# A two-layer gated cross-attention block: first batch's keys first, int8 conversion spread over the turns, context normalised on ScalarE

## The diff under test

It reorders the loads and the prologue so that batch 0's masks, context and key weights come first, forms the key, query and value biases separately, moves the int8 conversion out of the prologue, the last turn and the drain into turns 0 to 6 in 18 pieces instead of 12 (six at the end of turn 0, then two per turn), normalises the contexts of batches 2 to 7 on ScalarE (M) with scale and shift from VectorE, and cuts VectorE's first weight step W0 into W0 and W3. It also puts `keep_clock` fillers into the prologue and takes one from each turn.

```diff
-    ("qh R S0 S1 K1 qm S2 V0 S3 kh V1 S4 V2 N0 T0 T1 S5 T2 T3 S6 PV0 PV1 S7 km T4 T5 S8 PV2 PV3 N1 T6 T7 S9 PV4 PV5 W0 "
-     "S10 T8 T9 S11 PV6 PV7 N2 S12 T10 T11 S13 PV8 PV9 S14 N3 PV10 PV11 E S15 W1 X0 X1 D W2 QX A G Q K0 OUT C"),
+    ("qh R S0 S1 K1 qm S2 V0 S3 kh V1 S4 V2 N0 T0 T1 S5 N1 km T2 T3 S6 PV0 PV1 S7 W0 T4 T5 S8 PV2 PV3 M0 W3 T6 T7 S9 PV4 PV5 M1 "
+     "S10 T8 T9 S11 PV6 PV7 M2 S12 I T10 T11 S13 PV8 PV9 S14 PV10 PV11 E S15 X0 X1 D C QX W1 W2 J A G Q K0 OUT"),
...
-FIRST = "X0 X1 K0 K1 QX kh Q qh R1 V0 km V1 qm V2"
+FIRST = "X0 X1 K0 K1 kh QX km Q qh qm R1 V0 V1 V2"
-LAST_TURN = "S15 W1 D W2 A G OUT NK0 NK1 I8 I9"
+LAST_TURN = "S15 D W1 W2 A G OUT NK0 NK1"
 DRAIN = (
-    "T0 T1 NV0 T2 T3 I10 PV0 PV1 nkh NV1 T4 T5 I11 PV2 PV3 NV2 WT0 T6 T7 PV4 PV5 nkm WT1 T8 T9 WT2 PV6 PV7 TV WT3 T10 T11 PV8 PV9 "
+    "T0 T1 NV0 T2 T3 PV0 PV1 nkh NV1 T4 T5 PV2 PV3 NV2 WT0 T6 T7 PV4 PV5 nkm WT1 T8 T9 WT2 PV6 PV7 TV WT3 T10 T11 PV8 PV9 "
...
-I_EARLY = 8
-WAITS_FILLED = {"A": 3, "OUT": 2, "S": 3}
+WAITS_FILLED = {"A": 3, "OUT": 2, "S": 2}
+FIRST_FILLED = {"w": 9, "ctx": 4, "X1": 2, "K0": 2, "K1": 2}
...
+        if name in ("I", "J"):
+            if turn == 0 and name == "J":
+                yield from (("I", piece, 0) for piece in range(INT8_FIRST))
+            elif 0 < turn < NB - 1:
+                yield "I", INT8_FIRST + 2 * (turn - 1) + (name == "J"), 0
+            continue
...
+            for t, n in ((m_int, "mask0"), (m_bytes, "mask1")):
+                sp.dma_start(t, a[n]).then_inc(masks_loaded, 16)
+            sp.dma_start(craw[0][0:KP, :], a["ctx_n"][0]).then_inc(craw_loaded[0], 16)
             for t, n in ((graw[:, :], "scal"), (vecs, "vecs")):
                 sp.dma_start(t, a[n]).then_inc(small_loaded, 16)
-            sp.dma_start(craw[0][0:KP, :], a["ctx_n"][0]).then_inc(craw_loaded[0], 16)
             sp.dma_start(x[:, 0:2, :], a["x"][:, 0:2, :]).then_inc(x_loaded, 16)
...
-            sp.dma_start(x[:, 2:NB, :], a["x"][:, 2:NB, :]).then_inc(tokens_and_projection_loaded, 16)
-            for n in range(1, NBUF):
-                sp.dma_start(craw[n][0:KP, :], a["ctx_n"][n]).then_inc(craw_loaded[n], 16)
...
-            for n in range(NBUF):
-                load_keep(0, n)
+            load_keep(0, 0)
             sp.wait_ge(one_stored, 32)
             for i in range(2):
                 constant_rows(0, i)
+            sp.dma_start(w_raw[:, :, 2 * D:4 * D], a["w_attn0"][:, :, 2 * D:4 * D]).then_inc(rest_loaded, 16)
+            sp.dma_start(craw[1][0:KP, :], a["ctx_n"][1]).then_inc(craw_loaded[1], 16)
+            sp.dma_start(mqk_bytes, a["maskqk"]).then_inc(rest_loaded, 16)
+            sp.dma_start(x[:, 2:NB, :], a["x"][:, 2:NB, :]).then_inc(tokens_and_projection_loaded, 16)
+            load_keep(0, 1)
+            load_keep(0, 2)
+            sp.dma_start(craw[2][0:KP, :], a["ctx_n"][2]).then_inc(craw_loaded[2], 16)
...
-            for n in range(3):
-                sp.dma_start(wT1[n][:, :], a[f"ffn0_{n}"]).then_inc(ffn_w_loaded[0], 16)
             sp.wait_ge(const_rows[0], 64)
             place_fill(s, 0)
             store_keys(s, 0)
             store_queries(s, 0)
             place_keys(s, 0)
             place_queries(s, 0)
+            for n in range(3):
+                sp.dma_start(wT1[n][:, :], a[f"ffn0_{n}"]).then_inc(ffn_w_loaded[0], 16)
...
+            def normalise_context(n, c):
+
+                i = n % NBUF
+                act.wait_ge(scale_ready, n - 1)
+                act.activation(craw[i][0:KP, c * D:(c + 1) * D], craw[i][0:KP, c * D:(c + 1) * D], ACT.Identity,
+                               scale=c_r[:, c:c + 1], bias=c_shift[:, c:c + 1]).then_inc(attn[0]["ctx_normed"], 1)
...
+                    mask_rows()
                     context_moments(0)
-                    mask_rows()
-                    for k in range(1, 1 + KC):
-                        normalise(0, k)
+                    normalise_first_context(0)
...
-                    biases()
+                    key_bias()
                     keys(0, 0, 0)
                     keys(0, 1, 0)
+                    query_bias()
...
-                    quantise_int8(0)
-                    quantise_int8(1)
                     keys(0, 0, 1)
-                    for piece in range(2, I_EARLY):
-                        quantise_int8(piece)
```

More of the change, by code:

```diff
@@ L74 @@
 )
+INT8_PARTS = 6
+INT8_FIRST = 6
 NORM = {"x01": 2, "x_rest": 4, "first_1": 13, "rest_1": 14}
 TAIL_NORM = (11, 15)
-I_EARLY = 8
-WAITS_FILLED = {"A": 3, "OUT": 2, "S": 3}
+WAITS_FILLED = {"A": 3, "OUT": 2, "S": 2}
+FIRST_FILLED = {"w": 9, "ctx": 4, "X1": 2, "K0": 2, "K1": 2}
 LN_EXP_SET, SILU_SET = 6, 18
 LAG = {"T": -1, "PV": -1, "E": -1, "D": -1, "G": -1, "OUT": -1, "S": 0, "A": 0, "W": 0, "I": 0, "TV": 0, "TS": 0, "WT": 0, "C": 3, "R": 2, "R1": 1, "XR": 0,
-       "K1": 1, "V": 1, "kh": 1, "km": 1, "qh": 1, "qm": 1, "N": 2, "X": 2, "QX": 2, "Q": 2, "K0": 2,
+       "K1": 1, "V": 1, "kh": 1, "km": 1, "qh": 1, "qm": 1, "N": 2, "M": 2, "X": 2, "QX": 2, "Q": 2, "K0": 2,
        "NK": 0, "NV": 0, "nkh": 0, "nkm": 0}
@@ L117, in turn_items @@
             continue
-        if kind in ("T", "PV", "E", "D", "G", "OUT", "S", "A", "K", "V", "kh", "km", "qh", "qm", "N", "C", "R", "X", "QX", "Q") and not 0 <= n < NB:
+        if kind in ("T", "PV", "E", "D", "G", "OUT", "S", "A", "K", "V", "kh", "km", "qh", "qm", "N", "M", "C", "R", "X", "QX", "Q") and not 0 <= n < NB:
             continue
@@ L170, in build_program @@
         c_nt = sb("c_nt", [KP, KC])
+        c_shift = sb("c_shift", [KP, KC])
         eps_col = sb("eps_col", [128, 1])
@@ L302, in build_program @@
         gexp_ready, var_ready, std_ready = sem("gexp_ready"), sem("var_ready"), sem("std_ready")
+        scale_ready, rest_loaded = sem("scale_ready"), sem("rest_loaded")
         w0_scaled, bias_mm, bias_ready = sem("w0_scaled"), sem("bias_mm"), sem("bias_ready")
@@ L333, in _ @@
         def _(sp):
+            for t, n in ((m_int, "mask0"), (m_bytes, "mask1")):
+                sp.dma_start(t, a[n]).then_inc(masks_loaded, 16)
+            sp.dma_start(craw[0][0:KP, :], a["ctx_n"][0]).then_inc(craw_loaded[0], 16)
             for t, n in ((graw[:, :], "scal"), (vecs, "vecs")):
                 sp.dma_start(t, a[n]).then_inc(small_loaded, 16)
-            sp.dma_start(craw[0][0:KP, :], a["ctx_n"][0]).then_inc(craw_loaded[0], 16)
             sp.dma_start(x[:, 0:2, :], a["x"][:, 0:2, :]).then_inc(x_loaded, 16)
-            for t, n in ((m_int, "mask0"), (m_bytes, "mask1"), (mqk_bytes, "maskqk")):
-                sp.dma_start(t, a[n]).then_inc(masks_loaded, 16)
             sp.wait_ge(one_row, 2)
@@ L602, in _ @@
         def _(act):
-            for lo in (0, 2 * D):
-                act.dma_start(w_raw[:, :, lo:lo + 2 * D], a["w_attn0"][:, :, lo:lo + 2 * D]).then_inc(w_raw_loaded, 16)
+            act.dma_start(w_raw[:, :, 0:2 * D], a["w_attn0"][:, :, 0:2 * D]).then_inc(w_raw_loaded, 16)
             def root(number, dst, var, **offset):
@@ L640, in _ @@
             context_deviations(0)
-            act.wait_ge(w_raw_loaded, 32)
+            act.wait_ge(w_raw_loaded, 16)
             scale_weights(w_k, 2, D)
@@ L661, in prep_step @@
                     if n == 0 and l == 0:
-                        act.wait_ge(bias_ready, 1)
+                        act.wait_ge(bias_ready, 2)
                     act.wait_ge(s["q_mm"], n + 1)
@@ L698, in attention @@
                         first_deviations(NORM["x_rest"], 2, NB)
-                    elif l == 0 and n == 0 and kind == "QX":
+                    elif l == 0 and n == 0 and kind == "K" and k == 0:
                         first_deviations(NORM["x01"], 0, 2)
@@ L702, in attention @@
                     elif l == 0 and n == 0 and kind == "V" and k == 0:
+                        act.wait_ge(rest_loaded, 32)
                         scale_weights(w_v, 2, 2 * D)
@@ L709, in attention @@
                             context_deviations(n)
+                        elif kind == "M":
+                            normalise_context(n, k)
                         elif kind == "TS":
@@ L851, in mask_rows @@
             def mask_rows():
-                dve.wait_ge(masks_loaded, 48)
+                dve.wait_ge(masks_loaded, 32)
                 chain(dve.tensor_scalar(m_keep, m_int, 0.0, None, ALU.not_equal))
@@ L859, in mask_rows, with query_mask @@
                 last.then_inc(mask_rows_ready, 1)
+            def query_mask():
+                dve.wait_ge(rest_loaded, 32)
                 dve.tensor_scalar(maskqk[:, :], mqk_bytes.bitcast(U8)[:, 0:SK], 0.0, -INF, ALU.not_equal, ALU.mult)
@@ L866, in gate_factors, with key_bias, query_bias, value_bias @@
                 chain(dve.reciprocal(gates[:, 4:6], gates[:, 4:6]))
-            def biases():
+            def key_bias():
                 dve.wait_ge(bias_mm, 1)
-                dve.tensor_scalar(b_q[0][:, :], banks[0][:, 0:HALF], float(HD) ** -0.5, None, ALU.mult)
```

(79 more changed lines are left out.)

## The program it belongs to

```python
# B=8 batches, 112 tokens, 375 context rows, width 256, 16 heads of 16
def layer0_attention(x, ctx):                       # float32
    xn, cn = layer_norm(x)*g_x + b_x, layer_norm(ctx)*g_kv + b_kv
    q, (k, v) = xn @ w_q, split(cn @ w_kv)
    a = softmax(where(mask == 0, -1e9, q @ k.T * 16**-0.5))
    return (a @ v) @ w_proj + b_proj
def layer0_ffn(z):                                  # int8 fake quantisation
    s_w = max|w| per row / 127;  w_q = clip(round(w / s_w), -128, 127) * s_w
    h = silu(quant(z) @ gate.T) * (quant(z) @ up.T)
    return quant(h) @ down.T
x = x + tanh(g_xattn[0]) * layer0_attention(x, ctx)
x = x + tanh(g_ffn[0]) * layer0_ffn(norm(x))
# layer 1: attention over the raw context, then an FFN whose weights and
# activations are quantised to FP4 in blocks of 16
x = x + tanh(g_xattn[1]) * layer1_attention(x, ctx)
x = x + tanh(g_ffn[1]) * layer1_ffn(norm(x))
```

## Baseline

| | before |
|---|---|
| median of 3 runs | 620.89 us |
| profiled execution: time, span | 626.07 us, 624.0 us |
| mean granted TensorE clock | 0.902 |
| busy: PE, DVE, ACT, POOL | 495.9, 395.4, 245.1, 131.8 us |
| chain that ended last | PE 46%, DVE 24%, issue 22%, ACT 4%, DMA 2% |

### One profiled run, no edit

The page is one execution under the profiler, slowest core; times in us unless marked ns, Lnnn a source line. Parts: engine busy times, 40 slices in busy tenths (PEclk is TensorE's granted clock), DMA queues, the critical chain, the costliest instruction groups (busy, mean ns, idle before and its releaser), DMA issues.

```text
span 624.0 us, 10674 instructions
## 1 busy us (share of the span) xinstructions
PE 495.9 (79%) x3980; PEld 336.3 (54%) x3996; DVE 395.4 (63%) x1205; ACT 245.1 (39%) x534; POOL 131.8 (21%) x147
## 2 busy tenths in 40 slices
PE   0884749888998979928547799999999887779884
PEld 0562436665666646714434466666667454455663
DVE  2369536877867645787976255555555464688972
ACT  2151216546546523514722155355354243222221
POOL 2021201353553531400012012112112000022110
PEclk9996669999989985968978699999999898889997
DMA  6567756366445270130023663663552300000000
GB/s 177 127 190 196 212 97 137 105 129 126 112 83 133 72 170 2 46 74 2 0 46 102 116 134 84 139 135 94 104 127 71 76 3 1 0 9 15 8 16 15
DMA packets 42342, 54.36 MB, mean 87 GB/s; under 512 B 19068, under 2 KB 35260, under 8 KB 40718
## 3 DMA queue, kind: packets, MB, share of 16 engines
q1 hardware_dynamic: 41746, 52.63, 36.5%
q10 hardware_dynamic: 544, 1.05, 0.6%
HBM read 40.53 MB, written 12.95 MB: 86 GB/s over the span
## 4 chain that ended last, share of the span: by engine, by line
PE 46%; DVE 24%; issue 22%; ACT 4%; DMA 2%; POOL 1%; SPq 0%; POOLq 0%; ACTq 0%; DVEq 0%
PE psum L1332 8%; PE psum L1572 4%; PE psum L1370 4%; PE psum L1388 4%; PE psum L1349 4%; DVE arena L960 3%; PE psum L1401 3%; PE psum L1315 3%; PE psum L1589 3%; PE psum L1441 3%; DVE arena L964 2%; PE psum L1434 2%; DMA arena<-in_ctx_n 2%; PE psum L1293 1%; DVE arena L934 1%
## 5 line engine op out<-in xcount | busy, mean ns | idle before, releaser
L715 ACT ACTIVATE arena<-psum 125x448 f32<-125x448 f32 x192 | 94.1, 541 | 60.8 <-PE psum L1388 59.1
L1370 PE MATMUL psum<-arena 99*112 99x375 bf16 (+1 forms) x256 | 89.9, 367 | 35.0 <-issue 18.4
L964 DVE CUSTOM_DVE_ANT_0 arena<-psum,maskqk 112x375 bf16<-112x375 f32 x128 | 68.4, 545 | 49.2 <-issue 48.5
L960 DVE TENSOR_REDUCE arena<-psum 112x1 f32<-112x375 f32 x128 | 65.9, 541 | 32.0 <-PE psum L1370 31.2
L509 POOL TENSOR_TENSOR arena<-arena 128x750 f32<-128x750 f32 (+1 forms) x32 | 34.1, 1064 | 241.8 <-ACT arena L686 241.8
L1388 PEld LDWEIGHTS psum<-arena 102*125 102x125 bf16 x768 | 69.1, 145 | 14.1 <-ACT arena L715 3.5
L1388 PE MATMUL psum<-arena 102*125 102x112 bf16 x768 | 72.2, 228 | 1.7 <-ACT arena L715 1.7
L1370 PEld LDWEIGHTS psum<-arena 99*112 99x112 bf16 (+1 forms) x256 | 34.4, 137 | 66.2 <-issue 34.5
L1332 PE MATMUL psum<-arena,w_k 128*128 128x375 f32 x128 | 57.5, 580 | 1.9 <-DVE arena L934 1.9
L1401 PE MATMUL psum<-arena 125*32 125x112 f32 x1536 | 58.9, 273 | 0.0
L1349 PE MATMUL psum<-w_v,arena 128*125 128x256 f32 x192 | 54.7, 412 | 1.0 <-ACT w_v L633 0.6
(11 more groups left out here) (191 smaller groups left out, 744.9 us busy)
## 6 DMA issues: line engine op xcount, KB each, us to landing
k_scr<-arena SPq DMA_DIRECT2D x48, 187.5 KB, 2.7
arena<-k_scr SPq DMA_DIRECT2D x16, 562.5 KB, 6.2
arena<-k_scr SPq DMA_DIRECT2D x16, 375.0 KB, 7.8
arena<-in_ctx_n SPq DMA_DIRECT2D x8, 375.0 KB
arena<-k_scr SPq DMA_DIRECT2D x16, 187.5 KB, 9.0
arena<-in_ctx_T SPq DMA_DIRECT2D x8, 375.0 KB, 4.2
q_scr<-arena SPq DMA_DIRECT2D x48, 56.0 KB, 2.5
arena<-q_scr SPq DMA_DIRECT2D x16, 168.0 KB, 3.2
```

The source lines that it names most:

```text
L715: act.activation(pr[k % NP], t_bank[k % 2][0:KP, 0:GROUP * SQ], ACT.Exp).then_inc(s["p_ready"], 1)
L960: dve.tensor_reduce(nmax[:, k:k + 1], s_bank[at_bank][0:SQ, 0:SK], AX.X, ALU.max, negate=True).then_inc(s["nmax_ready"], 1)
L964: dve.tensor_tensor_reduce(masked[at_bank], s_bank[at_bank][0:SQ, 0:SK], maskqk[:, :], 1.0, -2 * INF, ALU.add, ALU.max, accum_out=nmax[:, ...
L1370: pe.matmul(s_bank[at % NS][0:SQ, 0:SK], qx[i][0:rows, k, :], kx[i][0:rows, k, :], start=True, stop=True).then_inc(s["s_mm"], 1)
```

## On the chip

New time over old: 0.971, so faster.

The changed kernel took 605.35 us (median of 4 runs, 603.02 to 605.65) against 623.19 us (4 runs, 620.41 to 625.65) on the same chip: a ratio of 0.971, 95% interval 0.967 to 0.975. The profiled execution took 605.35 us, span 603.6 us, against 626.07 and 624.0 us; that of the kernel before lies just above its four runs, so the spans differ by more (20.4 us) than the medians (17.8 us). In the ratios of the first four experiments, three slow runs of the kernel before (627.14 to 630.49 us) are left out.

The account below looks back on a forecast made before the run. Up to turn 1 nothing computes at full rate, as the start waits for data. 18 us before turn 1, 4 in the turns and 2 in last turn and drain: 24 off 620.9, about 597 us, 8 in 10 between 586 and 609.

Parts of the forecast that it names:

- 18 before turn 1: Start to turn 1: earlier context, less bias work and no conversion ahead of the maxima start turn 1 near 68, 18 us earlier.
- 4 in the turns: Later turns: normalisation off VectorE and the cut weight step, against two int8 pieces, save 0.6 us per turn, 4 in all.
- 2 in the last turn and the drain: Last turn and drain: they lose four int8 conversion pieces, saving 2 us.
- first scores would start near 40 us: Prologue: first keys about 9 us earlier, low keys about 15, so first scores near 40 instead of 55.00.
- 2 of 20 us: Turn 0 ends about 20 us earlier, but feed-forward weights queue ahead of turn 1's rows, so turn 1 gains 18.
- the way to slower that I had named: Weight lump holds turn 1 at its old start, int8 pieces lie open, 11 us: about 632 us; slower by over 1% 0.02.
- its end 20 us earlier: Turn 0: without 12 us of int8 conversion ahead of the maxima, it ends about 20 us earlier.
- 12 us of conversion: Turn 0: VectorE converts int8 weights until 60.07 ahead of the maxima; the change removes these 12 us there.
- two waits of 0.91 and 0.86 us: Later turns: waits targeted by taking context normalisation off VectorE and cutting the weight step in two.

Follow-up runs that it names:

- the first four experiments: Edits of the changed kernel: turn 1's rows ahead of weights, 591.30 us; normalisation back on VectorE, 607.43; weight step in one lump, 608.07; both undone, 612.21.

## Looking back

### Why the prediction was right, and where its steps failed

The forecast was 597 us (586 to 609), about 24 us faster: 18 before turn 1, 4 in the turns, 2 in the last turn and the drain (a turn is one batch of layer 0's attention; the drain finishes the last one). The median fell from 623.19 to 605.35 us, 17.8 us. Direction and range held; the split of the sum did not. By the profiled spans, which differ by 20.4 us, the part before turn 1 gave 12.5 us less than forecast and the rest 9.0 us more, so the total is partly luck.

**Main cause.** Almost half of the gain lies in turns 1 to 6 of layer 0, where TensorE stopped waiting for VectorE: from turn 1's first scores to turn 6's transpose of the maxima the kernel took 135.38 us before and 126.19 us after, 9.2 of the 20.4 us. TensorE's idle time fell by 6.4 us and its busy time by 2.8. The waits on VectorE's row maxima of the scores and on the normalised context, 4.5 + 3.5 us, vanished, though VectorE's busy time rose from 97.90 to 99.33 us. It was the length and the place of VectorE's work between the maxima that held TensorE, not its sum. With normalisation alone put back on VectorE the stretch took 131.0 us, with the first FP4 weight step alone in one lump again 131.5, with both 141.1 (one profiled execution each).

**The prologue: mechanism right, price wrong.** I said that the first scores would start near 40 us and turn 1 near 68, 18 us earlier, with the weights queued ahead of turn 1's rows taking only 2 of 20 us. The first scores started at 44.88 instead of 55.00, after TensorE had stood idle 5.35 us for query rows loaded back from DRAM; turn 1 started at 80.67 instead of 86.14: 5.5 us. SyncE, which issues nearly all transfers, waited until 52.7 us for constant rows that it had issued behind the int8 weights, then issued weights until 61.2, and turn 1's rows came last. That is most of the way to slower that I had named, in which the weights hold turn 1 at its old start. With turn 1's rows put ahead of that wait and of those weights, and nothing else changed, turn 1 started at 68.38 and the kernel took 591.3 us (in its profile 6.0 us of this is a last turn at a higher clock). So the missing 12 us were the order of SyncE's transfers, not work. The Trainium skill, DMA: Bandwidth & Descriptors, Queues, rings and completion order, says that each DMA engine takes a queue's descriptors in ring order; the trace fits that, as SyncE waited 8.2 us for constant rows issued by 44.5 us behind the int8 weights of 36.6 to 38.0 us, but no run moved the order in the rings alone. What the matmuls that the change adds to the prologue to hold TensorE's clock are worth was not tested.

**Turn 0: a term counted that hardly held TensorE.** I expected its end 20 us earlier, since the maxima no longer stand behind 12 us of conversion. Its transpose of the maxima came at 61.25 instead of 72.66, 11.4 us: the first scores gave 10.1 of it, and turn 0 itself became only 1.3 us shorter. In the kernel before, TensorE's waits for VectorE in turn 0 come to 3.4 us in all, 2.3 of them for row maxima, so the conversion had run mostly beside TensorE's own work. Afterwards its waits for row maxima were still 2.5 us, and from 45 to 62 us it was busy 13.95 of 17 us at a granted clock of 0.70.

**The turns: undersized by half.** I took 0.6 us per turn, 4 us in all, because I charged one of the two int8 pieces per turn (0.96 us) against two waits of 0.91 and 0.86 us; that sum gives 0.8. Measured: 9.2 us. Leaving all twelve int8 conversion pieces of turns 1 to 6 out took 10.9 us of work from VectorE and shortened the stretch by 0.9 us. They are cheap only because two other loads left their places: with normalisation and the weight lump back, the same pieces cost 10.4 us, the wait on the normalised context growing from 3.5 to 7.6 us and the granted clock falling from 0.98 to 0.93. TensorE's idle time is 3.7 us of it; the other 6.7 us are longer busy time, and whether the pieces cause the lower clock each time is open. Pieces that lie open in the turns, for 11 us, are the other half of the way to slower that I had named, and those two parts of the change prevent it. Without pieces, normalisation and lump cost 5.4 us (130.7 against 125.3). The other 4.7 us (135.4 to 130.7) come from the rest of the order, of which I tested no single item. One filler, a matmul whose result is not used, was taken from each turn; it accounts for at most about 1.3 us, going by layer 1, where six turns fell from 144.2 to 142.9 us and one other item moved too.

**Last turn and drain.** I said 2 us for the four conversion pieces taken from there. The profiled turn 7 is 2.8 us shorter, but the drain, from its transpose to the next stage's first gate product, takes 36.4 us against 36.0. And turn 7 follows the clock more than the pieces: it took between 16.8 and 26.3 us in eight profiles, 11.0 us in its later part at full clock, 16.9 us at 0.50. That swing is larger than the price of a single step, so the medians do not show the steps.

**Not foreseen.** Behind turn 7's transpose another 3.0 us were saved. Six turns of layer 1 gave 1.3 of them, and layer 1's last turn 2.9 (21.18 against 18.25 us, at a granted clock of 0.92 and 1.00); the other stages lost 1.3. In the seven profiles with the change that last turn took 18.2 to 18.9 us; why is not shown.

### What to carry to other kernels

Between the items that the bounding engine waits for, count how long the helper's longest uninterrupted piece is, and what it queues behind, rather than its total busy time: the same twelve pieces of VectorE's conversion work cost 0.9 or 10.4 us depending on what stood beside them. When a prologue is shortened, follow every transfer in the queue to the second stage; a load moved behind the first stage's rows stands ahead of the second stage's. And before a step is priced by medians, see whether a later stage's clock moves by more than the step is worth.

### What the runs showed of the hardware that was not expected

Turn 7's clock. Turn 7 is the last batch of layer 0's attention. After a wait for rows at its start the granted clock of its later part was 0.50 to 0.66 in five profiles (waits of 3.08, 2.07, 1.81, 1.73 and 1.45 us) and 1.00 in three (1.62, 1.42 and 0.48 us), so that the wait's length alone doesn't decide it: after 1.45 us it was 0.51, after 1.42 us 1.00, with the same matmuls ahead. The Trainium skill, TensorE: Matmul & The Clock Gate, Part 1, says that the gate passes either half or all of the pulses, 1.2 or 2.4 GHz; a share of 0.50 and one of 1.00 fit that, and by that rule the shares between are averages over a stretch with both. The later part took 16.9 us at 0.50 against 11.0 us at 1.00, 1.5 times as long and not twice.

VectorE beside GpSimd. In one turn of the changed kernel three scalings of an int8 piece took 2.57 us where six took 1.79 us elsewhere, and a GpSimd operation ran next to the three:

```profile
71.81 1.79 DVE L940 TENSOR_SCALAR wT<-wT,w_inv 128x256 f32<-128x256 f32 x6
```

```profile
121.94 2.57 DVE L940 TENSOR_SCALAR wT<-wT,w_inv 128x256 f32<-128x256 f32 x3
...
122.30 1.80 POOL L562 TENSOR_TENSOR w<-w_const,w 128x768 f32<-128x768 f32 x1
```

The kernel before has the same in a token normalisation, 1.18 us beside a GpSimd subtraction that ends 0.14 us before it, 0.41 us alone:

```profile
19.59 0.41 DVE L946 TENSOR_SCALAR arena<-x,x_mv,ln_r 112x256 f32<-112x256 f32 x1
...
114.84 1.51 POOL L509 TENSOR_TENSOR arena<-arena 128x750 f32<-128x750 f32 x1 [1.97 <-ACT arena L686]
...
115.31 1.18 DVE L946 TENSOR_SCALAR arena<-x,x_mv,ln_r 112x256 f32<-112x256 f32 x1
```

It can reach TensorE. In turn 0 of the changed kernel the small new operation that forms the shift for ScalarE's normalisation took 1.37 us instead of its usual 0.16, and ended with a GpSimd operation; the row maxima behind it came late, and TensorE waited 1.95 us for them:

```profile
53.91 1.51 POOL L529 TENSOR_TENSOR arena<-arena 128x750 bf16<-128x750 f32 x1 [0.94 <-ACT arena L711]
...
54.07 1.37 DVE L990 SCALAR_TENSOR_TENSOR c_shift<-c_mv,c_r 125x3 f32<-125x3 f32 x1
...
55.95 3.29 PE L1417 MATMUL psum<-arena 99*112 99x375 bf16 x7 [1.95 <-DVE arena L1006]
```

The Trainium skill, SBUF — State Buffer, Who interferes with whom, says that VectorE and GpSimd share one pair of ports under an exclusive lock. All these rows agree with one engine blocked until the other is through; no run here took GpSimd's operation away to show it.
